# Two graph layers on one core: turned attention units copied by PSUM bank, and a last batch with its own order, buffers and copies

## The diff under test

- The copy of a turned unit is two copies, one for each PSUM bank, with a semaphore each (`s_kept_left`, `s_kept_right`); the turn waits for each bank just before its four transposes. In slots named by `right_by_dve` DVE copies the right bank (11 units, only in the last batch).
- Products stand in any number of slots after their pair (`product_places`).
- In the last batch only: the pairs 1 and 3 are kept in `pw` (layer 0's weights, no longer in use) and not in `pt`; from unit 4 on every second unit's scores go into two banks of the ring; the second half of the rows is finished and stored in two parts of two row tiles.
- `scores_late` puts the scores of a unit behind the attention steps of its slot on TensorE.
- `PLANS` has new numbers in every batch.

```diff
-        "att1": (10, (1, 0, 1, 9, 6, 3, 9, 7, 3, 4, 2, 8, 1, 4, 6)), "elu": (19, 23, 25), "z": (22, 26),
-        "products": (4, 5, 8, 8), "turn_first": (1, 2, 3, 5, 6, 7, 9, 10, 17, 25, 27, 28, 30, 31),
-        "exp_first": (0, 1, 2, 3, 5, 14, 16, 19, 20, 23, 24, 25, 26, 30), "max_late": (4, 20, 21, 24, 25, 26, 27),
+        "att1": (8, (1, 0, 2, 0, 3, 3, 7, 3, 10, 7, 6, 0, 3, 4, 3, 6, 6)), "elu": (18, 23, 25), "z": (23, 26),
+        "products": ((6, 2), (4, 4), (8,), (8,)), "turn_first": (0, 1, 2, 4, 7, 9, 10, 25, 27, 28, 29, 30, 31),
+        "exp_first": (0, 1, 2, 3, 5, 11, 15, 19, 20, 25, 26, 29, 30, 31),
+        "max_late": (4, 5, 16, 18, 19, 20, 21, 22, 24, 25, 26, 27, 30, 31), "scores_late": (19,),
+        "right_by_dve": (),
...
     -1: {
...
-        "rdn": (19, 37), "mul": (20, 37), "proj": (30, 40), "ln2": (30, 44), "norm2": (32, 48),
+        "att2": (34, (2, 1, 6, 0, 4, 15, 8, 4, 10, 4, 10)), "min": (45,), "elu2": (45, 46), "residual1": (47, 48),
+        "variance": (49,), "norm1": (50,), "x1T": (51,), "q": (52,), "k": (53,), "v": (60,), "den": (20, 29, 30),
+        "rdn": (21, 30, 34), "mul": (22, 31, 36), "proj": (24, 32, 36), "ln2": (25, 32, 40), "norm2": (27, 35, 42),
+        "products": ((2, 0, 1, 0, 2, 0, 1, 2), (1, 1, 1, 1, 1, 2, 1), (2, 2, 3, 1), (5, 1, 2)),
+        "turn_first": (0, 1, 2, 4, 5, 6, 8, 10, 14, 15, 17, 26, 27, 29),
+        "exp_first": (1, 3, 4, 5, 6, 7, 8, 9, 13, 15, 17, 19, 21, 22, 26, 30),
+        "max_late": (1, 4, 7, 16, 19, 21, 22, 25, 26, 27, 28, 29, 30, 31),
+        "scores_late": (2, 3, 4, 5, 14, 20, 23, 25, 27, 28, 30),
+        "right_by_dve": (3, 4, 6, 7, 14, 16, 17, 20, 23, 27, 28),
...
+    TWO_SCORES_FROM = 4
...
+    def parts(b):
+
+        return ((0, HALF), (HALF, HALF + 2), (HALF + 2, NT)) if b == B - 1 else ((0, HALF), (HALF, NT))
...
+    def two_scores(b, n):
+
+        return b == B - 1 and n >= TWO_SCORES_FROM
+
+    def in_weights(b, p):
+
+        return b == B - 1 and p % 2 == 1
...
+        def score_banks(b, n):
+            return ring[:, 0:N] if two_scores(b, n) and n % 2 == 0 else pscore[:, :]
...
+        def turned_place(engine, b, n):
+
+            it, h = n // H, n % H
+            p, t = it // 2, it % 2
+            if in_weights(b, p):
+                after(engine, f_att2.full, b, NT // 2)
+                after(engine, s_pv, b, p - 1)
+                return pw[:, 2 * h + t, :]
+            buffer, pair_before = buffer_of(b, p, h)
+            if pair_before >= 0:
+                after(engine, s_pv, 0, pair_before + 1)
+            return pt[:, buffer, t, :]
...
             def turn(b, n):
                 pe.wait_ge(s_den.sem, s_den.at(b, n + 1))
-                if b * UNITS + n > 0:
-                    pe.wait_ge(s_kept.sem, s_kept.at(b, n))
                 for jt in range(NT):
+                    if jt % TC == 0 and b * UNITS + n > 0:
+                        side = s_kept[jt // TC]
+                        pe.wait_ge(side.sem, side.at(b, n))
                     last = nc.tensor.transpose(pturn[:, jt * P:(jt + 1) * P], sm[:, n % NS, jt * P:(jt + 1) * P],
                                                ident[:, :])
                 last.then_inc(s_turn.sem, 1)
...
             def keep_turned(b, n):
-                buffer, tile_of_pair, pair_before = kept_in(b, n)
-                if pair_before >= 0:
-                    after(act, s_pv, 0, pair_before + 1)
+                dst = turned_place(act, b, n)
                 after(act, s_turn, b, n + 1)
-                nc.scalar.activation(pt[:, buffer, tile_of_pair, :], pturn[:, :], ACT.Copy).then_inc(s_kept.sem, 1)
...
+                for c, side in enumerate(s_kept):
+                    if c == 0 or n not in plan(b)["right_by_dve"]:
+                        columns = slice(c * BANK, (c + 1) * BANK)
+                        nc.scalar.activation(dst[:, columns], pturn[:, columns], ACT.Copy).then_inc(side.sem, 1)
...
+            def keep_turned_right(b, n):
+                dst = turned_place(dve, b, n)
+                after(dve, s_turn, b, n + 1)
+                nc.vector.tensor_copy(dst[:, BANK:N], pturn[:, BANK:N]).then_inc(s_kept[1].sem, 1)
```

More of the change, by code:

```diff
@@ L73 @@
+        "weights": (8, 9, 9, 9, 11, 12, 12, 13, 13, 14, 14, 14, 14, 15, 17, 17),
[4 rows of a table added]
+        "rdn": (22, 37), "mul": (23, 38), "proj": (27, 42), "ln2": (29, 44), "norm2": (32, 47),
+        "products": ((4, 4), (3, 5), (8,), (6, 2)), "turn_first": (0, 1, 2, 4, 6, 7, 9, 22, 24, 27, 28, 29, 31),
+        "exp_first": (0, 1, 2, 3, 6, 8, 11, 18, 20, 22, 23, 26, 30),
+        "max_late": (0, 1, 2, 4, 5, 9, 18, 20, 21, 22, 24, 25, 26), "scores_late": (13, 19, 24, 25, 26),
+        "right_by_dve": (),
     },
@@ L147, in placed @@
         return places.get((stage, slot), ())
+    product_places = {}
+    for b in range(B):
+        for p, counts in enumerate(plan(b)["products"]):
+            for i, count in enumerate(counts):
+                slot = UNITS * b + FIRST_UNIT + 2 * H * (p + 1) + i
+                product_places.setdefault(slot, []).append((b, p, sum(counts[:i]), sum(counts[:i + 1])))
     def unit(slot):
@@ L170, in build, with in_half, ln2_before, buffer_of @@
     RING = 3
[L172 to L176, removed]
+    def parts(b):
+        return ((0, HALF), (HALF, HALF + 2), (HALF + 2, NT)) if b == B - 1 else ((0, HALF), (HALF, NT))
+    def in_half(b, i):
+        first, end = parts(b)[i]
+        places = slice(first % HALF, first % HALF + end - first)
+        return end - first, places, slice(places.start * P, places.stop * P)
+    def ln2_before(b, i):
+        return sum(end - first + LN2_MORE for first, end in parts(b)[:i])
+    def two_scores(b, n):
+        return b == B - 1 and n >= TWO_SCORES_FROM
+    def in_weights(b, p):
+        return b == B - 1 and p % 2 == 1
+    def buffer_of(b, p, h):
+        k = (b * HALF + (p // 2 if b == B - 1 else p)) * H + h
+        return k % NR, (k - NR) // H
     with ExitStack() as ctx:
@@ L263, in build @@
         assert NT * N + FK * F + D <= 2 * NR * N and NS >= NT // 2
-        px = [ps(f"px{n}", [P, BANK]) for n in range(RING)]
+        ring = ps("px", [P, RING * BANK])
+        px = [ring[:, n * BANK:(n + 1) * BANK] for n in range(RING)]
         pscore = ps("pscore", [P, N])
@@ L338, in room, with give_up @@
                 return px[bank_of[f, b, k]]
+            def give_up(banks):
+                for used in list(held):
+                    if bank_of[used] in banks:
+                        f, b, k = used
+                        after(pe, f.done, b, k + 1)
+                        held.remove(used)
+                assert not any(bank_of[used] in banks for used in opened)
             def filled(instruction, f, b, k=0):
@@ L499, in scores @@
                 it, h = n // H, n % H
-                if b * UNITS + n > 0:
+                if two_scores(b, n) and n == TWO_SCORES_FROM:
+                    give_up((0, 1))
+                elif two_scores(b, n):
+                    pe.wait_ge(s_max.sem, s_max.at(b, n - 1))
+                elif b * UNITS + n > 0:
                     pe.wait_ge(s_max.sem, s_max.at(b, n))
@@ L504, in scores @@
                 for c in range(NC):
[L505 removed]
+                    last = nc.tensor.matmul(score_banks(b, n)[:, c * BANK:(c + 1) * BANK], qst[:, h, it * P:(it + 1) * P],
                                             kst[:, h, c * BANK:(c + 1) * BANK], start=True, stop=True)
@@ L519, in products @@
                 if first == 0:
-                    pe.wait_ge(s_kept.sem, s_kept.at(b, (p + 1) * 2 * H))
+                    for side in s_kept:
+                        pe.wait_ge(side.sem, side.at(b, (p + 1) * 2 * H))
                     if p == 0:
@@ L533, in products, with rows_of_rdn, projection @@
                     last.then_inc(s_pv.sem, 1)
[L535 to L538, removed]
-                    last = nc.tensor.transpose(dst[:, t * P:(t + 1) * P], on[:, t, :], ident[:, :])
-                filled(last, f_rdn, b, half)
-            def projection(b, half):
-                dst = room(f_proj, b, half)
-                after(pe, s_oT, b, half + 1)
-                for t in range(TC):
+            def rows_of_rdn(b, i):
+                dst = room(f_rdn, b, i)
+                after(pe, s_dnr, b, 3 * i + 3)
+                count, places, _ = in_half(b, i)
+                for t in range(places.start, places.stop):
+                    last = nc.tensor.transpose(dst[:, t * P:(t + 1) * P], on[:, t, :], ident[:, :])
+                filled(last, f_rdn, b, i)
+            def projection(b, i):
+                dst = room(f_proj, b, i)
+                after(pe, s_oT, b, i + 1)
+                count, places, _ = in_half(b, i)
+                for t in range(places.start, places.stop):
                     last = nc.tensor.matmul(dst[:, t * P:(t + 1) * P], oT[:, t * P:(t + 1) * P], wos[:, :],
                                             start=True, stop=True)
```

(162 more changed lines are left out.)

69 lines of the change are left out of this document (36 added, 33 removed), and 36 rows, old and new, of the table PLANS.

## What the kernel has to compute

```python
def _L1_gnn_ref(x, adj, wq, bq, wk, bk, wv, bv, wo, bo):
    ...
    scores = jnp.einsum('bhnd,bhmd->bhnm', q, k) / jnp.sqrt(jnp.float32(HD))
    scores = jnp.where(adj[None, None] == 0, -jnp.inf, scores)
    attn = jnp.nan_to_num(jax.nn.softmax(scores, axis=-1), nan=0.0)
    out = jnp.einsum('bhnm,bhmd->bhnd', attn, v)
    out = out.transpose(0, 2, 1, 3).reshape(b, n, D_OUT)
    return out @ wo.T + bo
x = _layernorm(x + _L0_gnn_ref(x, adj, ...), axis=-1)
x = _layernorm(x + _L1_gnn_ref(x, adj, ...), axis=-1)
```

## Where the time went without the edit

| what | value |
|---|---|
| median of 3 runs | 1163.42 us (1163.29 to 1164.58) |
| profiled execution: its own time, its span | 1160.12 us, 1158.3 us |
| PE, DVE, ACT busy over the span | 93%, 75%, 73% |
| copy of a turned unit (L833), mean | 1020 ns, 256 times |
| exponential (L825), mean | 1145 ns, 256 times |
| row maximum (L1105), mean | 1223 ns, 256 times |
| chain that ended last, line `PE pturn L514`, share of the span | 18% |
| chain: turns at the start and end of the last batch's stream | 1060.12 us and 1138.4 us |

### Its profile

The page is one execution under the profiler, slowest core; times in us unless marked ns, Lnnn a source line. Parts: engine busy times, 40 slices in busy tenths (PEclk is TensorE's granted clock), DMA queues, the critical chain, the costliest instruction groups (busy, mean ns, idle before and its releaser), DMA issues.

```text
span 1158.3 us, 21458 instructions
## 1 busy us (share of the span) xinstructions
PE 1075.4 (93%) x8122; PEld 847.6 (73%) x8122; DVE 864.8 (75%) x2176; ACT 844.6 (73%) x1313; POOL 49.0 (4%) x40
## 2 busy tenths in 40 slices
PE   6989999999999999999999999999999997887774
PEld 4858768877788778877788768877788776755542
DVE  3867678776988779786888769786897767676653
ACT  1381488677967888777976888678876889768874
POOL 0000100010000100010000000010000100010000
PEclk9999999999999999999999999999999998979998
DMA  6010110002000200103000200003000110002000
GB/s 211 1 38 1 42 51 1 1 6 78 1 29 1 56 28 2 28 1 83 1 28 2 56 29 1 29 1 80 3 2 28 37 29 1 28 2 64 4 8 19
DMA packets 37541, 32.12 MB, mean 28 GB/s; under 512 B 3648, under 2 KB 30272, under 8 KB 37440
## 3 DMA queue, kind: packets, MB, share of 16 engines
q1 hardware_dynamic: 37440, 30.75, 9.5%
HBM read 13.96 MB, written 4.19 MB: 16 GB/s over the span
## 4 chain that ended last, share of the span: by engine, by line
PE 83%; DVE 7%; ACT 6%; issue 3%; DMA 1%; POOL 0%; SPq 0%; DVEq 0%; POOLq 0%; ACTq 0%
PE px L412 18%; PE pturn L514 18%; PE po L529 9%; PE px L460 9%; PE pscore L505 8%; PE px L387 4%; ACT pt L833 3%; PE px L380 3%; PE px L486 2%; DVE sm L1105 2%; PE px L430 2%; PE px L422 1%; PE px L440 1%; PE px L494 1%; PE px L546 1%
## 5 line engine op out<-in xcount | busy, mean ns | idle before, releaser
L1105 DVE CUSTOM_DVE_ANT_0 sm<-pscore,mask 128x1024 f32<-128x1024 f32 x256 | 313.1, 1223 | 166.3 <-PE pscore L505 112.5
L833 ACT ACTIVATE pt<-pturn 128x1024 f32<-128x1024 f32 x256 | 261.1, 1020 | 186.3 <-PE pturn L514 155.1
L514 PE MATMUL pturn<-ident,sm 128*128 128x128 f32 x2048 | 270.8, 276 | 31.3 <-ACT pt L833 31.2
L825 ACT ACTIVATE sm<-sm,nb 128x1024 f32<-128x1024 f32 x256 | 293.0, 1145 | 4.1 <-DVE nb L1109 4.1
L514 PEld LDWEIGHTS pturn<-ident,sm 128*128 128x128 f32 x2048 | 236.9, 142 | 75.2 <-issue 62.9
L412 PE MATMUL px<-hx,pw 128*128 128x257 f32 x1024 | 239.4, 382 | 2.4 <-DVE pw L971 2.4
L412 PEld LDWEIGHTS px<-hx,pw 128*128 128x128 f32 x1024 | 190.6, 191 | 34.9 <-issue 5.9
L505 PE MATMUL pscore<-kst,qst 96*128 96x512 f16 x512 | 154.7, 383 | 7.5 <-DVE mx L1105 7.2
L460 PEld LDWEIGHTS px<-h2x,pw 128*128 128x128 f32 x1024 | 123.5, 193 | 6.8 <-DVE pw L998 0.9
L460 PE MATMUL px<-h2x,pw 128*128 128x129 f32 x1024 | 126.3, 276 | 0.4 <-DVE pw L998 0.4
L529 PE MATMUL po<-pt,vs 128*32 128x256 f32 x2048 | 121.3, 383 | 1.2 <-ACT pt L833 1.2
(11 more groups left out here) (127 smaller groups left out, 1081.3 us busy)
## 6 DMA issues: line engine op xcount, KB each, us to landing
el<-in_x SPq DMA_DIRECT2D x8, 512.0 KB, 4.3
pt<-in_adj SPq DMA_DIRECT2D x1, 4096.0 KB, 14.2
xin<-in_x SPq DMA_DIRECT2D x8, 512.0 KB, 4.2
qst<-xin SPq DMA_DIRECT2D x32, 128.0 KB, 2.7
kst<-rrep SPq DMA_DIRECT2D x32, 128.0 KB, 2.6
out_y<-on SPq DMA_DIRECT2D x16, 256.0 KB, 2.3
qst<-xin SPq DMA_DIRECT2D x32, 64.0 KB, 2.2
kst<-rrep SPq DMA_DIRECT2D x32, 64.0 KB, 2.0
```

Source lines behind the costliest of these rows:

```text
L514: last = nc.tensor.transpose(pturn[:, jt * P:(jt + 1) * P], sm[:, n % NS, jt * P:(jt + 1) * P], ident[:, :])
L825: nc.scalar.activation(sm[:, n % NS, :], sm[:, n % NS, :], ACT.Exp, bias=nb[:, n:n + 1], scale=SCALE, accum_out=den[:, n:n + 1]).then_inc( ...
L833: nc.scalar.activation(pt[:, buffer, tile_of_pair, :], pturn[:, :], ACT.Copy).then_inc(s_kept.sem, 1)
L1105: nc.vector.tensor_tensor_reduce(out=sm[:, n % NS, :], in0=pscore[:, :], in1=mask[:, n // H, :], scale=1.0, scalar=-3.0e38, op0=ALU.add, o ...
```

## A guess before measuring

TensorE was taken to bound the middle, the loop over one turn buffer the last batch. 1163.4 - 2 (middle) - 2 (change into last batch) - 10 (last batch) - 5 (end) = 1144.4, called 1146 us, range 1137 to 1157.

## Measured

Change in run time: -2.5%.

The kernel after the change takes 1133.28 us (median of 4 runs, 1133.03 to 1133.75); the kernel before took 1163.36 us in the same comparison (4 runs, 1156.27 to 1164.58). The ratio is 0.9754, with a 95% interval of 0.9715 to 0.9793: 30.1 us less. The kernel before spreads widely: 17 more executions in a later comparison lay between 1155.47 and 1165.48 us, median 1159.49, so the drop of the medians is 26 or 30 us, by which comparison is taken. The two profiled executions span 1158.3 and 1132.0 us, 26.3 us apart, and that is the difference taken apart here.

A forecast was written before the change was run, and what follows sets the result against it.

The forecast's parts named there:

- The loop over the one turn buffer bounds the last batch: Last batch: copy 1.02, gap, turn 1.06, gap, copy again after 2.33 us; this loop takes 72.2 of 80.5 us.
- The stream falls from 80.5 to 70.5 us: Last batch, 31 units: overlap by bank, a second score buffer and products in small pieces save 10 us.
- the deduction: Last batch: DVE and ScalarE get in each other's way, so the sum of 1144.4 us is raised to 1146.
- ScalarE bounds the new stream at 64 us: Last batch: from 65 us of ScalarE, split copies add 5.6 us, 11 halves given to DVE take 6.6 away.
- The end is 5 us shorter: Behind the last products: 3 us of wait for a store and about 2 us of halved work saved.
- Attention steps in the middle have nothing to give: Middle batches: TensorE is busy 128.6 of 130 us; 2 us saved over all of them.
- The new places around the change into the last batch give 2 us: Around the change into the last batch: new places for the work save 2 us.
- The forecast started from 1163.4 us: Whole kernel before the change: 1163.4 us, from which all savings were subtracted.
- The strongest way to the other side: Middle: new step order makes TensorE wait 3 us more in seven batches, 21 against 15 saved: 1169 us; slower 0.05.

## Afterwards

### Why the prediction was right and wrong

Forecast were 1146 us (1137 to 1157) from 1163.4; measured were 1133.3. The direction was right and the drop of 17 us was too small by 13.

**The main cause of the outcome is in the last batch. Its stream of 32 attention units gave 11.5 of the 26.3 us between the two traces (85.6 to 74.1 us), because TensorE's products no longer stand in blocks and its turns no longer wait for a whole copy; the end behind it gave 5.6 us more.** The new slot numbers ahead of the last batch gave most of the rest: 2.7 us before the first unit and 5.8 in batch 6. With the products put back into blocks the kernel took 1140.9 us and the stream 81.5 us instead of 74.1; with the split of the copies put alone into the kernel before, the stream went from 85.6 to 81.5 us and the kernel from 1159.5 to 1150.3. That 7.4 and 4.1 us add up to the stream's 11.5 is chance, as they were taken in different kernels. With whole copies put back into the finished kernel the stream took 82.8 us, 8.7 more, and the kernel 1146.1; with one score buffer it took 78.5 us, 4.4 more. The parts need each other: what the three take away one at a time is more than they gave together, a part of it through the clock. And with the old slot numbers put back in every batch but the last the kernel took 1155.5 us, so the rest of the change brings only 4 us with the old numbers ahead of it (1159.5 us before, in the same comparison).

Point by point:

- *The loop over the one turn buffer bounds the last batch.* Right. The forecast read a round of 2.33 us off the timeline (copy 1.02 us, turn 1.06 us, two hand-overs); with the banks apart the undisturbed round is 2.09 us.
- *The stream falls from 80.5 to 70.5 us, 10 us saved, and 1.6 us of this go again as DVE and ScalarE get in each other's way.* The size was near. Between the forecast's own marks, the turn of unit 1 and the start of the last products, the stretch fell from 80.7 to 73.3 us; between the row maxima of units 0 and 31 it fell by 11.5 us. That the deduction was needed no row shows.
- *ScalarE bounds the new stream at 64 us, because two halved copies cost 5.6 us more and DVE's 11 halves take 6.6 away.* Wrong in both terms. The forecast added the two durations, 0.60 us each, but in the timeline a pair takes 1.09 us from start to end against 1.02 us for the whole copy: 0.07 us more a unit, 2.2 us in the batch. "ScalarE: Activation LUTs" of the Trainium skill, section "What ACT_TABLE_LOAD costs", says that activations one behind the other overlap by about 93 ns; the pair here overlaps by 0.10 us (two times 0.598 less 1.09), so the trace agrees. And with all halves on ScalarE the kernel took 1131.6 us, no more than with DVE's help: TensorE's round is 2.10 us too.
- *The end is 5 us shorter, 3 of them the wait for a store and 2 the halved work.* Right in size: from the start of the last products to the product with them 2.3 us less, from there to the end 2.65 us less, and 0.6 us less between the last row maximum and the last products. The wait for the store is gone from the timeline. No run took the parts of the end apart, and the split copies alone, with the old store and four row tiles, already made it 2.1 us shorter, so how much is the store's and how much the halved work's stays open.
- *Attention steps in the middle have nothing to give; 2 us over all middle batches.* Right in kind: six batches took 785.7 us instead of 786.5. The start of the trace, for which the forecast had no term, was 2.7 us shorter, and that is the new numbers: the first unit came at 141.6 us before and at 138.9 after, and at 142.2 us when the old numbers were put back in all batches but the last, each time at a mean clock of 0.98. (The clock moves this point too: the kernel before with only its copies split reached it at 138.1 us, at a clock of 1.00 and with the same program up to there.)
- *The new places around the change into the last batch give 2 us.* **This is the step that failed.** The forecast sized this term at 2 us; batch 6's stretch went from 119.5 to 113.7 us, 5.8 us, and the same new numbers gave the 2.7 us at the start. Much of the 5.8 us goes with the clock, for which the forecast had no term, though the trace of before showed 0.77 and 0.78 over 7.5 us each in this stretch. Read microsecond by microsecond, TensorE was at half clock for 20.5 us of the stretch before and for 10.3 after. What that is worth can be read from two kernels with the same program up to there: with one score buffer in the last batch TensorE was at half clock for 6.8 us and batch 6's stretch took 112.4 us, 1.3 less than in the kernel after. An estimate from this pair: 3.5 us fewer at half clock save 1.3 us, so 10.2 fewer save about 3.8 of the 5.8 us. (The mean clock times the length of the stretch would give 6.2 us, but that counts TensorE's idle time too; its busy time fell by 2.7 us.) The other 2 us or so would then be the places themselves, and these can do more: two kernels with the old numbers for batch 6 had the same 23.9 us at half clock, and their stretches took 118.6 us with the last batch's old list and 125.3 with its new one, where the kernel as a whole took 1155.5 us. Why the new places keep the clock up longer was not tried.
- *The forecast started from 1163.4 us.* The traces differ by 26.3 us, and 1163.4 less that is 1137.1; the other 3.8 us down to 1133.3 are the starting point. Three runs within 1.3 us of each other looked like a sharp number, but 17 later ones lay between 1155.5 and 1165.5 us with a median of 1159.5, while the kernel after stayed within 1 us. The forecast allowed nothing for that. So the miss of 12.7 us is, roughly, 3.8 of the starting point, 3.8 of batch 6, 3.1 of the last batch's stream (11.5 against the 8.4 that the sum was left with), 2.7 of the start and 0.6 of the end, less 1.2 in the middle.

The strongest way to the other side, three more us of waiting in each of seven batches, did not come: no middle batch grew by more than 0.7 us.

### What to carry to other kernels

Where one engine serves a loop of small steps and also has a long block of other work, look at the step that contains the block: here 3.66 us of products cost 1.7 to 3.1 us each time in a chain of steps of about 2.1 us, and with them cut into pieces of 0.6 to 1.1 us between the steps the stream was 7.4 us shorter. Measure such a part by taking it out of the finished kernel as well as by putting it alone into the old one: the split copies gave 4.1 us of the stream alone and 8.7 in the finished kernel. Free a double bank bank by bank when its reader and its next writer alternate. Before work is moved to a third engine, compare the rounds of all engines in the loop: when two of them are full at 2.09 and 2.10 us, relief for one gives nothing, and giving away 11 half copies here bought about 1 us of the 5.3 that they freed.

### What the runs showed of the hardware that was not expected

- The granted clock differs between executions of the same work. In the first 100 us the kernel before had a mean of 0.97 and the kernel with only the copies split 1.00, doing the same; the latter was 3.5 us ahead at its first unit. In windows of one microsecond the clock is 0.50 or 1.00, but for those in which it changes; at half clock a turn took 1.94 us instead of 1.06. "TensorE: Matmul & The Clock Gate" of the Trainium skill, Part 1, describes two states, 1.2 and 2.4 GHz, chosen by how busy TensorE has been; the rows agree with the two levels. The clock fell behind stretches where TensorE had gaps: in batch 6 of the kernel before TensorE worked 7.1 of 11.5 us at full clock, and from 963.1 us on it was at half. But gaps alone do not foretell it: in that kernel's last stream TensorE was idle for 19.4 of 85.5 us and the clock stayed at 1.00. The rows are from batch 6 of the kernel before: the stretch with gaps and the one at half clock behind it, and ten microseconds each around a later fall:

```profile
950.50:962.00 11.50, 7.11 (x52) 5.25 (x50) 8.84 (x20) 11.42 (x18) 0.00 (x0) 1.00 0.00 1
963.10:968.90 5.80, 5.58 (x25) 5.19 (x26) 4.51 (x9) 5.80 (x8) 0.00 (x0) 0.50 0.01 3
...
1008.00:1018.00 10.00, 6.62 (x34) 4.90 (x33) 5.61 (x12) 8.95 (x14) 0.00 (x0) 0.76 0.01 2
1018.00:1028.00 10.00, 5.78 (x29) 4.48 (x29) 8.42 (x25) 4.63 (x8) 1.64 (x1) 0.67 0.01 2
```

- Halving a copy of 1024 columns on ScalarE costs 0.07 us when the halves follow each other, not the 0.18 us by which two times 0.60 exceeds 1.02.
